# An own order and own rooms for the last two attention instances, weight splits spread over other slots, and reordered block products in a two-layer transformer kernel

### What does this kernel compute?

```python
x = x + _mha(_layernorm(x), ctx, ctx)              # 16 heads of 16, causal
h = _layernorm(x)
xn = _rmsnorm(h, w_ln1)
q, k, v = xn @ Wq.T, xn @ Wk.T, xn @ Wv.T           # causal attention, 16 heads
r = h + attention(q, k, v) @ Wo.T
xn = _rmsnorm(r, w_ln2)
logits = xn @ Wr.T                                 # 8 experts
top, idx = top_k(logits, 2)
probs = softmax(top)
hg = einsum('eih,th->eti', Wg, xn)                  # INTER = 512
hu = einsum('eih,th->eti', Wu, xn)
y = einsum('ehi,eti->eth', Wd, silu(hg) * hu)
x = x + r + (sum over the two chosen experts of probs * y)
x = x + _wkv(w, u, _layernorm(x), ctx)              # recurrence over 256 steps
x = x + _moe2(_layernorm(x))                        # 8 experts of 128 and a shared one
```

### What was edited?

The slot list ends with slot 7. What was in the last three slots (the probabilities of instance 7, the projection and routing of instances 6 and 7, the places of instances 5, 6 and 7) now stands in one list of its own for each engine, and instance 7 has buffers of its own (`xw`, `ctx` and `x1T`) for the attention rows, the second sum and the turned rows. In a slot TensorE and VectorE do the outputs of one instance ahead of the router of another. GpSimd splits four units in each of slots 0 to 4 and three, two and one in slots 5 to 7 (before: three in each of slots 0 to 7 and two in slot 8), two of them ahead of the roots, and SyncE issues the later loads of a slot behind its stack transfers. In the block loop TensorE turns the hidden rows of block k-1 ahead of the gate and up products of block k, where this stood between the two products; ScalarE copies them ahead of its Silu. The 23 register loads of the weights' columns stand ahead of the first transposition, where each stood ahead of its own block's gate product.

```diff
-SLOTS = range(-1, INST + 3)
-UNITS_OF = {-1: 1, **{s: 3 for s in range(8)}, 8: 2}
+SLOTS = range(-1, INST)
+LAST = INST - 1
+UNITS_OF = {-1: 1, **{s: 4 for s in range(5)}, 5: 3, 6: 2, 7: 1}
...
-    turn += ["X0", "X1"]
+
+    w = LAST - 1
+    turn += [f"hT{w}", f"ot{LAST}0", f"ot{LAST}1", f"hT{LAST}", "X0", "X1"]
+    act += [f"p{LAST}.{k}" for k in range(6)] + [f"o{LAST}0"] + [f"p{LAST}.{k}" for k in range(6, 12)] + [f"o{LAST}1", f"x2{w}", f"x2{LAST}"]
+    dve += [f"rk{w - 1}", f"wo{w}0", f"wo{w}1", f"ix{w - 1}", f"wo{LAST}0", f"wo{LAST}1", f"lg{w}", f"rk{w}", f"lg{LAST}", f"ix{w}", f"rk{LAST}", f"ix{LAST}"]
...
+        def att_of(w):
+            return xw if w == LAST else att
+
+        def sum_of(w):
+            return ctx if w == LAST else r2
+
+        def xT_of(w):
+            return x1T if w == LAST else x0T
...
+            def load_to(done):
+
+                nonlocal unit
+                while unit < min(done + STAGES, E_UNITS):
+                    load_unit(unit)
+                    unit += 1
+
+            def store_rows(w):
+                sp.wait_ge(rows_low.sem, rows_low.at(w))
+                b = w - BATCH
+                sp.dma_start(rows_d[b * TOK:(b + 1) * TOK, :].rearrange("(t p) d -> p t d", p=P), rows[:]).then_inc(rows_stored.sem, 16)
...
             for s in SLOTS:
                 p, n, m, w, v = stages(s)
-
-                while unit < min(split_by + STAGES, E_UNITS):
-                    load_unit(unit)
-                    unit += 1
-                split_by += UNITS_OF.get(s, 0)
+                todo = UNITS_OF[s]
+                load_to(split_by)
                 if p is not None and p + 1 < BATCH:
                     sp.wait_ge(context_ready.sem, context_ready.at(p))
                     sp.wait_ge(turn_filled.sem, turn_filled.at(f"k{p}"))
@@ -472,12 +498,15 @@
                         sp.wait_ge(cleared, 6 if p else 3)
                     write_stack(p)
                     read_stack(p, 0)
+                load_to(split_by + min(todo, 2))
                 if w is not None:
-                    sp.wait_ge(rows_low.sem, rows_low.at(w))
-                    b = w - BATCH
-                    sp.dma_start(rows_d[b * TOK:(b + 1) * TOK, :].rearrange("(t p) d -> p t d", p=P), rows[:]).then_inc(rows_stored.sem, 16)
+                    store_rows(w)
                 if p is not None:
                     read_stack(p, 1)
+                load_to(split_by + min(todo, 3))
+                split_by += todo
+            for w in (LAST - 1, LAST):
+                store_rows(w)
...
-                if w > BATCH:
+                if BATCH < w < LAST:
                     pool.wait_ge(scaled.sem, scaled.at(w - 1))
                     pool.wait_ge(s_pool, base_step[w - 1])
                 for t in range(TT):
-                    ins = pool.tensor_scalar(r2[:, t, :], xres[:, b, t, :], mv[:, w, t, 0:1], rstd[:, w, 0, t:t + 1], ALU.subtract, ALU.mult)
+                    ins = pool.tensor_scalar(sum_of(w)[:, t, :], xres[:, b, t, :], mv[:, w, t, 0:1], rstd[:, w, 0, t:t + 1], ALU.subtract, ALU.mult)
...
-                todo = list(range(unit, unit + UNITS_OF.get(s, 0)))
+                todo = list(range(unit, unit + UNITS_OF[s]))
                 unit += len(todo)
-                if todo:
-                    split(todo[0])
+                for u in todo[:2]:
+                    split(u)
                 if w is not None:
                     base(w)
                     second_root(w)
@@ -581,10 +610,15 @@
                     root(p + 1)
                 if w is not None:
                     lower_rows(w)
-                for u in todo[1:]:
+                for u in todo[2:]:
                     split(u)
                 if m is not None and m >= BATCH:
                     normal_rows(m)
+            normal_rows(LAST)
+            for w in (LAST - 1, LAST):
+                base(w)
+                second_root(w)
+                lower_rows(w)
...
+            w = LAST - 1
+            probabilities(LAST, 0)
+            high(f"hT{w}", A_UP, xT_of(w)[:, 0])
+            probabilities(LAST, 1)
+            unnormalised(LAST, 0)
+            probabilities(LAST, 2)
+            probabilities(LAST, 3)
+            square(w)
+            unnormalised(LAST, 1)
+            high(f"hT{LAST}", A_UP, xT_of(LAST)[:, 0])
+            upper_rows(w)
+            turned_rows(w)
+            square(LAST)
+            gap_exponential(w)
+            upper_rows(LAST)
+            turned_rows(LAST)
+            gap_exponential(LAST)
...
             for k in range(BLOCKS + 1):
+                if k:
+                    hidden_high(k - 1)
                 if k < BLOCKS:
                     silu(k)
                 if k:
-                    hidden_high(k - 1)
                     expert_rows(k - 1)
...
-                    if t == 0 and m > BATCH:
+                    if t == 0 and BATCH < m < LAST:
...
-                if w is not None:
-                    router(w)
                 if m is not None:
                     outputs(m)
                 if w is not None:
-                    weights_of(w)
+                    router(w)
+                    if s < LAST:
+                        weights_of(w)
+            w = LAST - 1
+            low(f"hT{w}", A_UP, xT_of(w)[:, 1], xT_of(w)[:, 0])
+            weights_of(w - 1)
+            places_of(w - 1)
+            second_sum(w)
+            mean_squares(w)
+            outputs(LAST)
+            scaled_rows(w)
+            low(f"hT{LAST}", A_UP, xT_of(LAST)[:, 1], xT_of(LAST)[:, 0])
+            tokens_of(w - 1)
+            second_sum(LAST)
+            router(w)
+            mean_squares(LAST)
+            scaled_rows(LAST)
+            places_of(w)
+            weights_of(w)
+            router(LAST)
+            tokens_of(w)
+            places_of(LAST)
+            tokens_of(LAST)
             block_table()
...
             result_rows()
+            weights_of(LAST)
...
-                if w is not None:
-                    pe.wait_ge(act_used.sem, act_used.at(f"x2{w}"))
-                    logits(f"lg{w}", x0T, A_WR)
                 if m is not None:
                     outputs(m)
+                if w is not None:
+                    router(w)
+            w = LAST - 1
+            exponents(LAST, 0)
+            turn_outputs(w)
+            ranks(w - 1)
+            exponents(LAST, 1)
+            projection(w)
+            values(LAST, 0)
+            values(LAST, 1)
+            exponents(LAST, 2)
+            exponents(LAST, 3)
+            values(LAST, 2)
+            values(LAST, 3)
+            outputs(LAST)
+            row_tokens(w - 1)
+            turn_outputs(LAST)
+            second_rows(w)
+            projection(LAST)
+            router(w)
+            ranks(w)
+            second_rows(LAST)
+            router(LAST)
+            row_tokens(w)
+            ranks(LAST)
+            row_tokens(LAST)
...
-            regs = {}
+            regs = [pe.value_load(offset[0:1, k:k + 1], min_val=0, max_val=(EXPERTS - 1) * 3 * E0) for k in range(BLOCKS)]
             for k in range(2):
                 turn_block(k)
             for k in range(BLOCKS + 1):
-                if k < BLOCKS:
-                    regs[k] = pe.value_load(offset[0:1, k:k + 1], min_val=0, max_val=(EXPERTS - 1) * 3 * E0)
-                    gate_up(act_b, f"G{k}", k, 0, regs[k])
                 if k:
                     turn_hidden(k - 1)
                 if k < BLOCKS:
+                    gate_up(act_b, f"G{k}", k, 0, regs[k])
                     gate_up(dve_b, f"U{k}", k, E0, regs[k])
```

More of the change, by code:

```diff
@@ L193, in high_events @@
             events += [f"pq{p}", f"pk{p}"]
-    return events
+    return events + [f"hT{LAST - 1}", f"hT{LAST}"]
 def kernel_body(nc, x_d, ctx_d, ctxT_d, w_d, c_d, out_d):
@@ L544, in base @@
                 pool.wait_ge(dve_used.sem, dve_used.at(f"wo{w}1"))
-                step(pool.tensor_tensor(xres[:, w - BATCH], xres[:, w - BATCH], r2, ALU.add))
+                step(pool.tensor_tensor(xres[:, w - BATCH], xres[:, w - BATCH], sum_of(w)[:], ALU.add))
                 base_step[w] = steps[0]
@@ L553, in lower_rows @@
                 pool.wait_ge(rows_high.sem, rows_high.at(w))
-                pool.tensor_tensor(rows[:, :, DIM:2 * DIM], att, rows[:, :, 0:DIM], ALU.subtract).then_inc(rows_low.sem, 1)
+                pool.tensor_tensor(rows[:, :, DIM:2 * DIM], att_of(w), rows[:, :, 0:DIM], ALU.subtract).then_inc(rows_low.sem, 1)
             step(pool.memset(vcols[:], 0.0))
@@ L682, in square @@
                 for t in range(TT):
-                    ins = act.activation(att[:, t, :], r2[:, t, :], ACT.Square, accum_out=ss[:, t:t + 1])
+                    ins = act.activation(att_of(w)[:, t, :], sum_of(w)[:, t, :], ACT.Square, accum_out=ss[:, t:t + 1])
                 ins.then_inc(squares.sem, 1)
@@ L689, in upper_rows @@
                     act.wait_ge(rows_stored.sem, rows_stored.at(w - 1))
```

(37 more changed lines are left out.)

### What did one profiled run look like?

How to read it: one execution, slowest core, us unless ns; L and a number is a source line. 1 busy time by engine, 2 the same in 40 slices (tenths; PEclk the granted TensorE clock), 3 DMA queues, 4 the chain that set the end, 5 groups by cost and what they waited for, 6 DMA issues and landing times.

```text
span 562.2 us, 9142 instructions
## 1 busy us (share of the span) xinstructions
PE 394.8 (70%) x3252; PEld 266.2 (47%) x3252; DVE 354.0 (63%) x886; ACT 195.4 (35%) x397; POOL 236.9 (42%) x215
## 2 busy tenths in 40 slices
PE   1469899998957674139999999940047686686687
PEld 1346676776845453115555555520023452453455
DVE  5877967977686736483332332315869779769754
ACT  4015444545533442202222222220017236245252
POOL 5768765867492944167882211027224030000000
PEclk9979999999988876559999999995559688688799
DMA  7685646457260200512332121011101000000000
GB/s 233 193 263 165 231 150 196 164 169 259 91 194 2 94 19 1 178 37 85 114 110 70 39 57 48 21 47 56 37 1 38 0 20 1 1 20 1 1 20 20
DMA packets 39675, 48.40 MB, mean 86 GB/s; under 512 B 3056, under 2 KB 31600, under 8 KB 39632
## 3 DMA queue, kind: packets, MB, share of 16 engines
q1 hardware_dynamic: 37760, 42.70, 23.2%
q0 software_dynamic: 1872, 5.11, 3.3%
HBM read 34.31 MB, written 13.50 MB: 85 GB/s over the span
## 4 chain that ended last, share of the span: by engine, by line
PE 44%; DVE 37%; issue 7%; DMA 4%; ACT 3%; POOL 3%; SPq 1%; DVEq 0%; ACTq 0%; POOLq 0%
DVE nmx L894 5%; PE dve_b L1355 4%; DVE work L876 3%; DVE we L1275 3%; PE act_b L1593 3%; DVE we L1223 3%; PE act_b L1614 3%; PE act_b L1355 2%; PE act_b L1410 2%; PE act_b L1412 2%; PE act_b L1429 2%; PE act_b L1595 2%; PE act_b L1594 2%; PE dve_b L1384 2%; PE act_b L1616 2%
## 5 line engine op out<-in xcount | busy, mean ns | idle before, releaser
L1142 DVE TENSOR_TENSOR probs<-turn_b,probs 128x512 f16<-128x512 f32 x23 | 15.9, 691 | 81.1 <-ACT probs L759 81.1
L894 DVE TENSOR_REDUCE nmx<-dve_b 128x2 bf16<-128x512 f32 (+1 forms) x96 | 59.9, 678 | 5.6 <-PE dve_b L1385 5.4
L618 POOL TENSOR_TENSOR krstd<-kvar,const 128x2 f32<-128x2 f32 x8 | 5.7, 708 | 117.7 <-DVE kvar L1236 103.8
L673 ACT ACTIVATE probs<-act_b 128x512 f32<-128x512 f32 x96 | 50.8, 602 | 11.0 <-PE act_b L1414 10.8
L520 POOL TENSOR_TENSOR we<-stage,we 128x1024 f16<-128x1024 f32 x24 | 51.7, 2156 | 2.0
L1384 PE MATMUL dve_b<-region 128*128 128x128 f16 (+1 forms) x256 | 38.1, 258 | 15.9 <-DMA region<-stack_rows 12.0
L595 POOL DMA_INDIRECT vcols<-token_rows,index x23 | 23.3, 1015 | 55.6 <-PE turn_b L1580 38.8
L1412 PE MATMUL act_b<-nmR,pick 128*128 128x256 bf16 (+1 forms) x256 | 38.7, 255 | 0.0
L1410 PE MATMUL act_b<-region 128*128 128x256 f16 (+1 forms) x128 | 38.5, 342 | 0.3 <-ACT probs L673 0.3
L517 POOL TENSOR_SCALAR we<-stage 128x1024 f16<-128x1024 f32 x24 | 25.1, 1047 | 26.3 <-DMA stage<-in_weights 26.3
L518 POOL TENSOR_SCALAR stage<-stage 128x1024 f32<-128x1024 f32 (+2 forms) x36 | 35.2, 978 | 0.0
(11 more groups left out here) (234 smaller groups left out, 1137.9 us busy)
## 6 DMA issues: line engine op xcount, KB each, us to landing
stage<-in_weights SPq DMA_DIRECT2D x24, 512.0 KB, 5.1
stage<-in_weights SPq DMA_DIRECT2D x11, 384.0 KB, 3.7
stack_rows<-misc SPq DMA_DIRECT2D x8, 512.0 KB, 3.1
stack_rows<-misc SPq DMA_DIRECT2D x16, 256.0 KB, 3.4
region<-stack_rows SPq DMA_DIRECT2D x16, 256.0 KB, 2.8
region<-stack_rows SPq DMA_DIRECT2D x32, 128.0 KB, 3.2
expert_rows<-probs SPq DMA_DIRECT2D x23, 128.0 KB, 1.8
xres<-in_x SPq DMA_DIRECT2D x4, 256.0 KB, 6.5
```

The costliest lines, as they stand in the source:

```text
L673: act.activation(probs[:, k % 6, :], act_b(name)[:], ACT.Exp, scale=SCORE_DOWN).then_inc(act_used.sem, 1)
L894: dve.tensor_reduce(nmx[h][:, t, h0:h0 + nh], dve_b(name)[:].rearrange("p (h n) -> p h n", h=nh), X, ALU.max, negate=True).then_inc(dve_us ...
```

### What were the times without the change?

| what | value |
| --- | --- |
| median of 3 runs | 564.14 us (562.96 to 564.5) |
| profiled execution, its own time | 563.97 us |
| its span in the profile | 562.2 us |
| TensorE busy | 394.8 us (70%) |
| VectorE busy | 354.0 us (63%) |
| GpSimd busy | 236.9 us (42%) |
| ScalarE busy | 195.4 us (35%) |
| 40 to 160 us: TensorE busy, granted clock | 111.05 of 120 us, 0.99 to 1.00 |
| 200 to 240 us: TensorE busy, granted clock | 19.70 of 40 us, 0.63 |
| 260 to 320 us: TensorE busy, granted clock | 55.47 of 60 us, 1.00 |

### What was expected?

TensorE was taken to bound the block loop, and a chain of small dependent steps at low clock the tail. 564.1 - 11.5 (loop) - 8 (tail) - 2 (fewer splits) + 2 (register loads) = 544.6, so 545 us, range 533 to 556.

### Did it help?

Faster: a run takes 1.5% less time than it did.

The changed kernel takes 555.78 us (median of 4 runs, 554.55 to 556.01) against 564.32 us before: a ratio of 0.9846, 95% interval 0.982 to 0.9871. It is 8.5 us faster; 19 us were forecast. The profiled execution took 555.89 us and has a span of 554.1 us, 8.1 us less than before.

The account below looks back on a forecast made before the run.

Parts of the forecast that it names:

- the fuller early slots: Early slots, given more GpSimd splits: may give back the about 2 us that fewer splits in the tail save.
- The block loop: Block loop: loads ahead and turning moved save 0.48 us for each of 22 blocks, about 10.5, perhaps 1 more before product down.
- The register loads at the start: Between block table and first transposition: 23 loads at 0.3 us each fit a gather wait under 10.4 us; charged 2 us.
- The slower case that I named: Loads of 1 us delay the loop 15 us, splits cost 2 us in each of five slots, 15 gained back: 574 us.
- The routing tail: Tail: instance 7's attention starts ahead of instance 5's router, 8 us less; fewer GpSimd splits there save about 2 us.
- The pause of VectorE: Tail: VectorE stood still 1.98 us at 188.61 us, put down to a GpSimd split; fewer splits there save about 2 us.

### Why the forecast of 19 us came out as 8.5

The main cause of the gain is the place of the turning (the transposition of a block's hidden rows) in the block loop. With that order alone in the old kernel, the time fell from 565.6 to 551.2 us and a turn, one block of the loop, from 5.3 to 4.56 us. The rest of the change gave most of this back: 8.4 us for register loads in series, and weight splits on GpSimd ahead of the roots that ate the shorter tail. Two steps of the forecast failed: the loads, put at 2 us, and the fuller early slots (a slot is one step of the pipeline over the attention instances), which were named but stood at nothing in the sum.

- **The block loop, forecast 11.5 us less, measured 15.0.** The step was right in its direction and too small. I put the gap ahead of each gate product down to the register load and counted on the loads' removal. The attribution held in the old order: with the loads alone taken ahead, the turn fell from 5.3 to 4.87 us. The gap of 0.31 us that I counted with was a large one; the mean is 0.26 (4.7 us in 18). But the new order needs no such removal: with the loads left in the loop, behind the turning, the turn was 4.56 us just the same. The product down no longer waits for VectorE's low halves of the hidden rows, which now have both products to hide behind: before, such a half ended at 320.84 us and the product began at 321.09; in the kernel after, it ended at 318.69 and the product began at 320.15. Why the load hides as well was not measured.
- **The register loads at the start, forecast 2 us more, measured 8.4.** This step failed by a factor of four. I took 0.3 us for each, from the gap that a load left in the loop; that was only the part of it that the products ahead of it did not hide. In series they take 254.94 - 239.38 = 15.6 us from the end of the table's offsets to the first transposition, 0.68 us each. I also took the transposition at 248.23 us for the first; it is the second block's. From the table's offsets (240.84 us) to the first block's transposition (246.68), which waits for the gather, it was 5.8 us in the kernel before, so only so much of the 15.6 us was hidden and not up to 10.4. The first transposition comes 18.6 us behind the last tokens, against 8.9 where the loads stay in the loop. With the loads put back into the loop, the kernel took 549.1 us against 555.8. The slower case that I named had the same mechanism at 1 us a load.
- **The routing tail, forecast 8 us and 2 more for fewer splits, measured 12.8 less.** The chain from the outputs of attention instance 5 to the last tokens fell from 76.0 to 63.2 us. The part that I forecast to stay, from the outputs of the last instance to its tokens, did stay (23.7 us, then 23.1). The 8 us were to come from the order, which lets instance 7 start earlier; the stretch from the outputs of instance 6 to those of 7 did fall by 8.5 us, from 23.4 to 14.9. But with the old split schedule under the new order it took 21.6 us, and the whole tail 73.8: the order alone shortened the tail by about 2 us, and most of the rest came with hardly any splits left among the small steps. What that would give in the old order, no run shows. The pause of VectorE that I put down to a split was one: its small step ran from 188.57 to 190.67 us, beside an instruction of a split on GpSimd from 188.52 to 190.64.
- **The fuller early slots, forecast to give back perhaps 2 us, measured 11.3 more.** This is the step that cost most, and it had no term in the sum. The slower case that I named did have roots held up, by 2 us in each of five slots. What counted was the place of the root, the short GpSimd step that VectorE needs to scale the next instance's rows. Two splits ahead of it, behind a third whose load waited for the stack transfers, put 13 us of splits in front of a root that takes 1 us, and VectorE waited 13.0 us for the roots instead of 2.8. With one split ahead of the roots and nothing else changed, the wait was 3.8 us and the kernel took 544.9 us; with three splits a slot and still two ahead, the wait fell to 3.6 us as well. In these two runs either alone was nearly harmless; the change had both. It is chance that the 544.9 us are the time forecast: that kernel has the late start and the faster loop, and the forecast had neither at its size.

That a split slows VectorE's small steps can be read in the kernel before: the comparison `reach` took 2.21 us at 166.48 us, beside an instruction of a split that ran from 166.27 to 168.39, and 0.44 us at 216.98, with no split running. The Trainium skill, page "SBUF — State Buffer", section "SBUF: two separate sides", states that VectorE and GpSimd share a pair of ports under an exclusive lock that one instruction keeps to its end, and that a VectorE operation with two SBUF inputs takes part in this against a GpSimd one that reads SBUF. These rows agree with it: `reach` has two inputs, began 0.2 us behind the split's instruction and ended 0.3 us behind its end.

### What carries over to other kernels?

Before moving work ahead of a short step on another engine, look for who waits for that step: an idle share says how much fits into a stage, and not what may stand in front of a 1 us root. A gap that an operation leaves in a pipelined loop is only the part that its neighbours do not hide; taken out of the loop and put in series it shows its full price, here 0.68 us instead of 0.3. Of a change with several parts, try the parts alone: here one of them was worth more than the whole.

### What did the runs show of the hardware?

A register load on TensorE from SBUF took 0.68 us in a series of 23, and it added nothing to a turn of the loop in which TensorE waits for no other engine (4.56 us with and without it). A gap in the stream of matmuls also costs more than itself, as far as the profile's modelled ends tell. In the chain the first product down behind a gap shows 0.28 us where the next show 0.11, and the first gate product 0.39 where the next show 0.22; in the new order, without the gaps, the first ones show 0.11 and 0.21. That first product is no slower than the others: on the timeline of the kernel before each gate product lasts 0.38 or 0.39 us, and they begin 0.22 us apart.

```profile
259.03 0.39 PE L1593 MATMUL act_b<-we,vcols 128*128 x1 [0.24 <-issue]
259.25 0.38 PE L1594 MATMUL act_b<-we,vcols 128*128 x1
259.47 0.38 PE L1595 MATMUL act_b<-we,vcols 128*128 x1
```

What is lost beside the gap is the overlap with the product ahead, 0.17 us each time.
